# Where ScalarE's filler copies and TensorE's mask matmuls stand in an attention stage

## The diff under test

In ScalarE's window the second filler copy of each window (the keys and values, the second or the fourth chunk of queries; near the end a projection) moves from ahead of the turned copy to between the exponentials of the next two units. The fourth chunk of queries, so far copied in window 0 of its own sequence, is now copied in window 2 of the sequence before. In TensorE's window both masks come directly behind the scores, ahead of the first transpose. No operation is added or taken away.

```diff
                         elif later(b, 1):
                             take_out(b - 1, 2)
-                        if w == 0 and later(b, 1):
-                            take_queries(b, slot, 3)
-                        if w == 1 and prep:
-                            take_keys(b + 1, other)
-                        elif w == 1:
-                            take_projection(b - 1, other, 0)
-                        if w == 2 and prep:
-                            take_queries(b + 1, other, 1)
                         copy_turned(b, 2 * w)
...
                         elif w == 0:
                             take_projection(b - 1, other, 1)
-                        if exists(b, w + 1):
-                            for nb, nu in pair(b, w + 1):
-                                exponent(nb, nu)
+                        following = pair(b, w + 1) if exists(b, w + 1) else []
+                        for nb, nu in following[0:1]:
+                            exponent(nb, nu)
+                        if prep:
+                            if w == 0:
+                                take_keys(b + 1, other)
+                            elif w == 1:
+                                take_queries(b + 1, other, 1)
+                            else:
+                                take_queries(b + 1, other, 3)
+                        elif w == 0:
+                            take_projection(b - 1, other, 0)
+                        for nb, nu in following[1:2]:
+                            exponent(nb, nu)
...
-                        turn(b, 2 * w)
                         for nb, nu in following:
                             mask(nu)
+                        turn(b, 2 * w)
```

## The program it belongs to

```python
x = x + _layernorm(_L1_attn_ref(_layernorm(x, axis=-1), ...), axis=-1)
# inside _L1_attn_ref:
q = jnp.einsum('bnc,ec->bne', xn, w_q)
kv = jnp.einsum('bnc,ec->bne', xn, w_kv)
k, v = jnp.split(kv, 2, axis=-1)
...
sim = jnp.einsum('bhid,bjd->bhij', q, k)
sim = jnp.where(causal_mask, max_neg, sim)
attn = jax.nn.softmax(sim.astype(jnp.float32), axis=-1).astype(sim.dtype)
out = jnp.einsum('bhij,bjd->bhid', attn, v)
...
out = jnp.einsum('bne,ce->bnc', out, w_out)
```

## The kernel as it stood

| what | value |
|---|---|
| median of 3 runs | 1035.18 us (1030.33 to 1043.4) |
| the profiled execution | 1031.83 us, span 1030.0 us |
| TensorE matmul busy | 878.7 us (85%) |
| VectorE busy | 628.1 us (61%) |
| ScalarE busy | 518.9 us (50%) |
| GpSimd busy | 377.4 us (37%) |
| TensorE busy from 400 to 650 us | 46.16, 47.97, 46.29, 46.16, 47.97 us in each 50 us |
| ScalarE busy in the same stretches | 35.68, 35.73, 36.65, 35.69, 35.73 us |

### Profiler output for the unedited kernel

How to read it: one execution, slowest core, us unless ns; L and a number is a source line. 1 busy time by engine, 2 the same in 40 slices (tenths; PEclk the granted TensorE clock), 3 DMA queues, 4 the chain that set the end, 5 groups by cost and what they waited for, 6 DMA issues and landing times. The chain is left out here.

```text
span 1030.0 us, 19457 instructions
## 1 busy us (share of the span) xinstructions
PE 878.7 (85%) x5848; PEld 708.4 (69%) x5848; DVE 628.1 (61%) x1843; ACT 518.9 (50%) x1650; POOL 377.4 (37%) x710
## 2 busy tenths in 40 slices
PE   3683507988889999999999999999869999999996
PEld 1353406878867777676777767677647888888885
DVE  7697684335455676666667576665657645546543
ACT  2335102333477776767767676776743343342432
POOL 5105156011165656566665556655530000000000
PEclk9895557998999999999999999999979999999999
DMA  9100016554410000000000000000000000000000
GB/s 316 59 1 0 0 36 189 175 184 149 165 33 6 7 6 2 6 5 5 5 5 5 0 5 5 5 1 1 1 1 1 7 4 11 11 10 10 1 11 20
DMA packets 39712, 37.79 MB, mean 37 GB/s; under 512 B 4992, under 2 KB 31456, under 8 KB 39264
## 3 DMA queue, kind: packets, MB, share of 16 engines
q1 hardware_dynamic: 37600, 32.81, 10.2%
q0 software_dynamic: 2048, 4.20, 1.3%
HBM read 26.77 MB, written 10.22 MB: 36 GB/s over the span
## 5 line engine op out<-in xcount | busy, mean ns | idle before, releaser
L780 POOL TENSOR_SCALAR pb<-pb,rec 128x128 f32<-128x128 f32 (+1 forms) x512 | 219.2, 451 | 199.5 <-DVE rec L963 199.3
L1046 ACT ACTIVATE pb<-ps_s,neg 128x128 f32<-128x128 f32 (+1 forms) x512 | 207.1, 452 | 6.7 <-DVE neg L956 6.7
L956 DVE TENSOR_REDUCE neg<-ps_s 128x4 f32<-128x1024 f32 (+1 forms) x96 | 113.1, 1219 | 111.1 <-PE ps_s L1201 94.5
L1189 PE MATMUL ps_s<-kt,qt 64*128 64x128 f32 (+1 forms) x1024 | 102.9, 340 | 29.7 <-ACT qt L1035 27.1
L1046 ACT ACTIVATION_READ_ACCUMULATOR pb<-ps_s,neg 128x1 f32 x512 | 122.7, 240 | 0.0
L1189 PEld LDWEIGHTS ps_s<-kt,qt 64*128 64x128 f32 x1024 | 75.8, 188 | 64.4 <-ACT qt L1035 33.1
L1219 PE MATMUL ps_t<-ident,pb 128*128 128x128 f32 x768 | 105.7, 282 | 4.8 <-ACT ot L1065 2.3
L1219 PEld LDWEIGHTS ps_t<-ident,pb 128*128 128x128 f32 x768 | 87.1, 144 | 23.5 <-issue 12.6
L1053 ACT ACTIVATE pt<-ps_t 128x1024 f32<-128x1024 f32 x48 | 49.2, 1025 | 85.1 <-PE ps_t L1219 85.1
L1394 POOL TENSOR_TENSOR rs_out<-ve_out,neg_half 128x4 f32<-128x4 f32 x8 | 8.1, 1008 | 224.9 <-DVE ve_out L1463 224.9
L968 DVE COPY pt<-ps_t 128x1024 f32<-128x1024 f32 x48 | 58.4, 1217 | 16.6 <-PE ps_t L1219 16.6
(11 more groups left out here) (271 smaller groups left out, 1923.1 us busy)
## 6 DMA issues: line engine op xcount, KB each, us to landing
w1b<-in SPq DMA_DIRECT2D x46, 256.0 KB, 2.9
sorted_x<-zero SPq DMA_DIRECT2D x1, 2944.0 KB, 13.2
xin<-sorted_x SPq DMA_DIRECT2D x46, 64.0 KB, 2.5
sorted_y<-res SPq DMA_DIRECT2D x46, 64.0 KB, 2.6
xs<-in SPq DMA_DIRECT2D x4, 512.0 KB, 5.8
w<-in SPq DMA_DIRECT2D x1, 2048.0 KB, 18.0
w<-in SPq DMA_DIRECT2D x2, 1024.0 KB, 7.6
out<-xs SPq DMA_DIRECT2D x8, 256.0 KB, 2.3
```

The source lines that it names most:

```text
L780: last = pool.tensor_scalar(v, v, rec[u % 2][:, j:j + 1], 1.0, ALU.mult, ALU.mult)
L956: dve.reduce_max(neg[u % 2][:, 0:heads], banks_of(u).rearrange("p (e k) -> p e k", e=heads), AX.X, negate=True).then_inc(q["max_ready"], 1)
L1046: last = act.activation(pb[u % 2][:, c], s[:, c], ACT.Exp, bias=neg[u % 2][:, j:j + 1], accum_out=tot[u % 2][:, j:j + 1])
L1189: pe.matmul(s[:, par * 512 + j * size:par * 512 + (j + 1) * size], qt[slot][m, p * W + rows:p * W + rows + P], kt[slot][m, 0:size], start= ...
```

## On the chip

The edit hardly moved the run time (-0.36%).

The kernel after takes 1029.57 us (median of 20 runs, 1028.18 to 1033.17), the kernel before 1033.5 us (20 runs, 1030.33 to 1043.4): a ratio of 0.9964, 95% interval 0.9949 to 0.9979. It is faster: by the ratio 3.7 us, by the two medians 3.9. The profiled execution took 1029.11 us with a span of 1027.3 us, against a span of 1030.0 us.

A forecast was written before the change was run, and what follows sets the result against it. The prediction took TensorE as busy almost throughout 16 attention sequences of 29.71 us. Per sequence, -0.70 + 0.40 + 0.60, less about 0.4, +0.3 gave about +0.2, times 16 about +3 on 1035: 1038 us, range 1022 to 1054.

The forecast's parts named there:

- the base of the sum: Attention stage: 16 sequences repeat every 29.71 us, TensorE busy almost throughout, one large gap of 1.81 us per sequence.
- The gap, sized well: TensorE's wait ahead of the scores at 508.09: those scores can start 0.70 us earlier, at 507.39, once per sequence.
- The sum of the schedule: Per sequence -0.70 + 0.40 + 0.60, less about 0.4 of slack, +0.3 from the last window: about +0.2 us.
- -0.70 + 0.60: Per sequence: scores start 0.70 us sooner; the query copy between the next exponentials takes 0.60 us again.
- 0.4 of slack: At the next scores, about 0.4 us per sequence of the delays was expected to be absorbed.
- The other way out: Exponentials' delays fall into slack, TensorE's gap shrinks: about 20 us saved, 1015 us; faster by over 2% given 0.14.
- The masks' price: Masks ahead of the transpose delay the turned copy: 0.40 us lost before the next exponentials, about 0.3 in the last window.
- earlier maxima: VectorE gets its scores sooner, but exponentials wait for ScalarE's own copies: no gain.

## Review

### Why the prediction was wrong

**Direction.** The forecast was 1038 us, some 3 us slower. The kernel took 1029.57 us, inside the stated range of 1022 to 1054, but it became faster: the kernel before took 1033.5 us, a ratio of 0.9964. The main cause is TensorE's clock. In the kernel before TensorE has a gap of 1.8 us at each of the fifteen changes of sequence. In its profiled run the granted clock fell to half, 1.2 GHz, for some 3.4 us behind two of these gaps, and that cost 3.21 us; the change shortens the gap to 0.80 us and the clock doesn't fall there. With the old order kept and four matmuls put into the gap, leaving no wait over 0.55 us there, the steady sequences stayed at 29.71 us, the falls were gone from its profile, and the kernel took 1029.45 us beside 1032.37: the ratio of 0.9965 is that of the change, 0.9964.

**The step that failed** is the base of the sum: 16 sequences that repeat every 29.71 us. Two of them took 31.31 and 31.34. The prediction priced the gap by the 0.70 us that the scores start sooner, and put at nothing what a stop of TensorE costs by the clock afterwards: 1.60 and 1.61 us in these two. The trace of the kernel before had it in sight: TensorE's granted clock was 0.97 from 400 to 450 us and from 550 to 600, and 1.00 in the stretches between. The Trainium skill, "TensorE: Matmul & The Clock Gate", section "HAM oscillation — how this bites in real kernels", tells of waits of TensorE that throw its clock back to half, to be paid by the matmuls behind the wait. The trace agrees on that: 1.00 in the gap, 0.50 behind it. But the waits told of there are longer ones, for a DMA; here 1.80 us were enough, in two of fifteen.

**The gap, sized well.** The forecast had the scores starting as soon as the exponentials before them end, 0.70 us sooner, which leaves 1.1 us of the gap. It is 0.80 in the kernel after, and 1.13 with the copies moved and the masks left. With the copies alone the window that holds the gap became 0.67 us shorter (9.62 instead of 10.29).

**The sum of the schedule, near by luck.** The forecast was +0.2 us per sequence, and the steady sequence went from 29.72 to 29.81 us, +0.09. By its own terms the sum gives -0.5 for the copies (-0.70 + 0.60, less 0.4 of slack) and +0.7 for the masks. Measured alone, the copies take off only 0.16 (29.56 us) and the masks add 0.59 (30.31 us); together these would be +0.43. It is less because both delay the same stretch, from a sequence's third turned copy (ScalarE's copy of transposed probabilities) to the first one of the next sequence: 8.01 us before, 8.38 with the copies alone, 8.68 with the masks alone, 8.72 with both. So the delays by the copies cost 0.51 us (0.37 in that stretch, 0.14 in the one behind it) and not the 0.2 that the sum has, and the overlap of the two delays, 0.34, which the sum doesn't have, made up for it. The other way out that the forecast named, that the delays fall into slack and the sequences become shorter, didn't come about either.

**The masks' price.** The forecast was 0.40 in one window and 0.3 or so in the last. With the masks moved alone, the stretch just named took 8.68 us instead of 8.01, the other two 11.48 instead of 11.43 and 10.16 instead of 10.29. So the size was about right, 0.59 in all against 0.7, but nearly all of it arose in one window. That the exponentials gain nothing from earlier maxima held: VectorE had its scores sooner (the masks end 1.81 us after the scores begin instead of 2.64) and the kernel was slower, 1036.19 beside 1032.37 us.

**What remains of the 2.7 us between the two spans.** From sequence 0 to 15 the kernel after is 446.22 - 444.34 = 1.88 us faster, made of -3.21 by the clock and +1.33 by the longer sequences. The first turned copy starts at 280.92 instead of 281.42 us; in the five profiles this start lies between 280.31 and 282.26, so it isn't put down to the change. The last sequence, from its first turned copy to its third, is 1.25 us shorter. With the masks moved alone it is 1.26 shorter, with the copies moved alone 0.57. The stage behind it takes back 0.93: 0.51 until its first large matmul starts, as with the masks moved alone, and 0.41 because TensorE's clock, at 0.50 there, rises later (the first fifteen matmuls start within 5.04 us instead of 4.63). Why it rises later was not tried.

**The better half.** The copies without the masks give 1025.21 us, 0.9924 of before: this half of the change has the gain of clock and the shorter sequence, and the masks' move costs about half of it again.

### What to carry to other kernels

Read the granted clock stretch by stretch before a sum is made, and look at what came ahead of each stretch that is under 1.00: a short gap of TensorE can cost nearly as much again in the matmuls behind it (here 1.60 us behind 1.80), in some repetitions and not in others, so one steady repetition doesn't show it. When a change makes two moves, run each alone: here one gave 7 us and the other took about half of it back. Where a gap can't be closed, matmuls whose results are overwritten can be worth their place (here 1029.45 us beside 1032.37), if they run only while the engine would wait.

### What the runs showed of the hardware that was not expected

The same gap of 1.8 us was followed by a fall of the clock in two sequences of the profiled run and by none in the other thirteen, though the matmuls ahead of it were the same. With gaps between the sequences of at most 1.46, 1.14, 0.80 or 0.55 us no fall showed in the sequences of the four other profiles, one each, where the granted clock was 1.00 throughout up to 730 us. Which part of the activity around the gap decides it is left open.
